# A four-layer conditional residual stack: the sums for the shared products moved to earlier tiles, the first pair begun on tiles still in SBUF, and several roundings put in another order

## The chip, the core and the metric

The kernel runs on one core of a Trainium2 chip. TensorE (PE in the rows) multiplies into PSUM, VectorE (DVE) and ScalarE (ACT) work on PSUM and SBUF, and SyncE (SP) issues nearly all transfers. The metric is device microseconds of one execution; lower is better. The profiled execution's own time and span are what the rows below belong to.

## The reference, cut to what matters

Eight samples of 512 tokens by 256 channels pass through four residual layers, each `x = x + layer(x)`.

```python
x = x + einsum('bnt,bot->bno', x, einsum('bg,got->bot', cond, weight * mask)) + bias     # a mixed matrix per sample
up, gate = x @ wu[e].T + bu[e], x @ wg[e].T + bg[e]                                      # one expert, e = argmax(cond)
x = x + (silu(up) * gate) @ wd[e].T + bd[e]                                              # 512 hidden units
x = x + sum_k w_k * (gelu(x @ G[e_k]) * (x @ U[e_k])) @ D[e_k]                           # two experts, 1024 hidden units each
      + (gelu(x @ Gs) * (x @ Us)) @ Ds                                                   # and one shared expert for all samples
x = x + x @ W_base.T + b_base + 2 * sum_e cond_e * (x @ A_e.T) @ B_e.T                   # low-rank adapted linear
```

Everything is float32. The kernel forms each product in three passes over halves of the operands (`three_passes`): a rounded part, called hi, and the rest, called lo, of weights and of activations. ACT makes the hi part (a copy that rounds), DVE makes the lo part (a subtraction).

## The kernel before

**Stages.** A prologue builds the mixed matrices from 16 rows of `mix_w`, loads sample 0 (`x0`) and applies the first layer to it. Then come the eight samples of the second layer, four tiles of 128 hidden units each. Then the third and fourth layer together: `own_walk(b)` does sample b's two experts, 16 tiles of 128 hidden units, 18 products each (12 into `ps_first` and `ps_second`, then 6 that go down into `ps_out` or `ps_mix`). `pair_walk(p)` does the shared expert for the samples a = 2p and b = 2p+1 together, in 8 tiles. The order is own 0, own 1, pair 0, own 2, pair 1, own 3, own 4, pair 2, own 5, own 6, pair 3, own 7.

**A tile of a pair.** Four products for two samples are had from seven (the code's p1, p5, p2, p6, p3, p7, p4, in this order, three matmuls each). The weights for them (`sides`, and `downs` for the way down) are combined once, on tiles 13 to 28 of samples 0 and 1 counted through, stored to HBM by `keep_shared` and read back by `load_pair`, two tiles of `sides` and three of `downs` at a time. The activations for them (`tx`) are four sums of x of the two samples: `make_tx` on DVE forms one, `split_tx` rounds it on ACT (`tx_hi`) and one tile later on DVE (`tx_lo`). The list `steps` in `own_walk` says after which tile each of the four is formed. p1 of a pair's first tile waits for all four, for `sides`, for the input of sample b and for the gelu of the last tiles.

ACT takes three results from the `ps_first` bank between products (`keep`: after p1, p6 and p7; PE's p6, p7 and p4 each wait for the one ahead) and one from `ps_second` after p5. It then rounds the two hidden tiles of the tile ahead, side 1 and side 0 (`split_pair_hidden`), DVE makes their lo parts, and PE takes them down between this tile's products (`pair_down`, 12 matmuls). So a tile is 33 matmuls; the first of a pair is 27, since it takes down only the last own tile.

**What sets the order.** Each engine has one queue, in the order in which the code calls; semaphores hold an instruction until what it needs is done, and everything behind it on its engine waits with it. On SP too: `load_pair` stands in one list with the loads of expert weights, and its wait for p4 or for the stores holds the loads behind it.

Names in the rows: L579 to L581 are the matmuls of the pair's products, L454 to L456 those of the others; L1129 is every lo part; L1281 is the hidden tile of own work, L971 its hi part; L859 is the hi part of a tile of weights (`ring_hi`); L1188 forms a `tx`, L888 its hi part; L891 is every `keep`; L900 is the hi part of a pair's hidden tile and L1200 the product that makes that tile; L1268 adds a layer's result to x; L1070 is the hi part of the first weight tile in the prologue.

Of the kernel before, what the change touches and what calls it, by code (L numbers as in the profile page):

```python
# [25 lines left out]
GEGLU_TILES = 1024 // P  # L26
# [13 lines left out]
WARMING = 6  # L40

# [17 lines left out]
T_ORDER = (T1, T2, T4, T3)  # L59
PREPARE_FROM = 13  # L60


# [20 lines left out]
def mixed_in(b):  # L83

    return 2 if b < 2 else b + 1


# [54 lines left out]
def build(nc, x_in, params_in, eye_in, mix_w_in, mask_in, swiglu_w_in, swiglu_bias_in, geglu_w_in,  # L142
          shared_w_in, base_in, lora_a_in, lora_b_in, out):
    with ExitStack() as ctx:
# [181 lines left out]
        def _(sp):  # L326
# [11 lines left out]
            load_mask(0)  # L338
            load_mix_w(3)
            for c in range(CT):  # L340
                sp.dma_start(x[:, 0, c, :], x_in[0, :, c, :]).then_inc(x0_landed[c], 16)
            load_mask(1)
            load_mix_w(4)
            load_mix_w(5)

# [55 lines left out]
            def load_pair(pair, start, end):  # L401
                for t in range(start, end):
                    g = first_tile_of_pair(pair) + t

                    if g == 0:
# [5 lines left out]
                    sp.dma_start(sides[:, g % 2].bitcast(F32), sides_kept[t]).then_inc(sides_landed[g % 2], 16)  # L411

                    wait(sp, pair_down_done[0], g - 2)
                    sp.dma_start(downs[:, g % 3].bitcast(F32), downs_kept[t]).then_inc(downs_landed[g % 3], 16)

# [6 lines left out]
            load_geglu(1, 0, 8)  # L422
            load_geglu(2, 0, 2)
            load_pair(0, 0, 2)
            load_geglu(2, 2, 4)
            load_pair(0, 2, 8)
            for pair in range(1, PAIRS):
# [23 lines left out]
        def _(pe):  # L451
# [94 lines left out]
            def pair_down(g, side, m):  # L546

                pair, t = divmod(g, GEGLU_TILES)
                if m == 0:
                    pe.wait_ge(pair_lo_done[side], g + 1)  # L550
                    pe.wait_ge(downs_landed[g % 3], 16 * (g // 3 + 1))
                start = side == 1 and pair > 0 and t == 0
# [13 lines left out]
            def pair_tile(pair, t):  # L566
# [22 lines left out]

                pe.wait_ge(sides_landed[g % 2], 16 * (g // 2 + 1))  # L590
                if t == 0:
# [180 lines left out]
        def _(act):  # L772
# [130 lines left out]
            def pair_tile(pair, t):  # L903
                g = first_tile_of_pair(pair) + t
                prior = 1 if pair == 0 else 2 * pair
                chain, fifth_bank = ps_first[:, t % 2, :], ps_second[:, 0, :]

                act.wait_ge(p1_done, g + 1)
                if t < 2:
# [7 lines left out]
                if t > 0:  # L917
                    split_pair_hidden(g - 1, 1)
                    split_pair_hidden(g - 1, 0)
# [64 lines left out]
            def walk(layer, b, parity):  # L984
                for j in range(TILES[layer]):
# [9 lines left out]
                    split_hidden(layer, b, j)  # L995
                    if layer == SWIGLU and is_at(b, 0) and j == 0:
                        for c in range(CT):
                            keep_first_input(c)
                    coming = ahead(layer, b, parity, j, 2)
                    if coming:  # L1000
                        split_weights(*coming)
                    if layer == SWIGLU and j == 0 and not is_at(b, LAST):
# [3 lines left out]
            def own_walk(b):  # L1006
                pair = b // 2
                steps = (1, 4, 7, 10) if b == 0 else (3, 9, 13, 14) if b % 2 == 0 else ()
                for j in range(TILES[GEGLU]):
# [20 lines left out]
                    if b == 2 and j == 7:  # L1030
                        split_mix_x(1, 1)
                    if b > 0 and j == 12:
                        split_mix_w(1, 0 if b == 1 else b)
# [29 lines left out]
            first_mix_w(0)  # L1063
            copy_own(2)
            first_mix_x(0)
            first_mix_x(1)
            copy_own(3)
            copy_own(4)
# [18 lines left out]
        def _(dve):  # L1087
# [235 lines left out]
            def walk(layer, b, parity):  # L1323
                for j in range(TILES[layer]):
# [12 lines left out]
                    if coming:  # L1337
                        split_weights(*coming)
                    if layer == SWIGLU and is_at(b, LAST) and j == 0:
                        normalise()  # L1340
# [9 lines left out]
            def own_walk(b):  # L1350
                pair = b // 2
                steps = (1, 4, 7, 10) if b == 0 else (3, 9, 13, 14) if b % 2 == 0 else ()
                for j in range(TILES[GEGLU]):
# [7 lines left out]
                    if j == 0:  # L1361
                        if b == 0:
                            add_out(SWIGLU, LAST)
                        if b == 2:
                            add_out(GEGLU, 0)
                        if b > 1:
                            add_out(GEGLU, b - 1)
                    coming = ahead(GEGLU, b, b % 2, j, 2)
                    if coming:
                        split_weights(*coming)  # L1370
                    if j - 1 in steps:
                        split_tx(pair, steps.index(j - 1))
# [24 lines left out]
                    if b > 2 and b != LAST and j == 5:  # L1397
                        add_mix(1, b - 1)
                    if b > 0 and j == 12:
                        split_mix_w(1, 0 if b == 1 else b)  # L1400
# [57 lines left out]
            first_mix_w(0)  # L1458
            first_mix_x(0)
            dve.wait_ge(mask_landed[1], 16)  # L1460
            mask_first(2)
            first_mix_x(1)
            mask_first(3)
# [81 lines left out]
```

## Time and profile before

| | |
|---|---|
| median of 3 runs | 998.18 us (996.54 to 998.21) |
| profiled execution | 997.61 us, of which the span from first to last instruction is 995.8 us |
| granted clock, mean | 0.988 |
| PE / DVE / ACT busy | 98% / 67% / 54% of the span |
| chain that ended last | PE 86%, DVE 7%, ACT 3%, issue 2%, DMA 1%, ACT's queue 1% |
| DMA | 125.46 MB, 126 GB/s mean |

A matmul's record is longer than its share of the pipeline, so PE's busy time says little. What counts is the distance between the starts of two matmuls, and the idle time in square brackets at the end of a row of the timeline, with what ended it.

### The profile page before, as it was taken

The page shows a single profiled execution, that of the slowest core. Times are in us where ns is not written, and L with a number is a line of the kernel's source. Part 1 is how long each engine was busy: PE and PEld are TensorE (multiplying, and loading weights), DVE is VectorE, ACT ScalarE, POOL GpSimd, SP SyncE. Part 2 cuts the span into 40 slices and gives each one's busy share as a digit, 9 for nine tenths or more (in the row PEclk, how much of TensorE's full clock was granted, in tenths as well). Part 3 has the DMA queues.
Part 4 walks back from the last instruction along what each step waited for, and adds up shares of the span by engine and source line. Part 5 has one row for each costly group of instructions (what it writes and reads, how often), then busy time and mean ns, then how long its engine had stood idle before and what let it go on. Part 6 is the DMA issues. An engine that isn't in the chain of part 4 may idle for free.

```text
span 995.8 us, 12288 instructions
## 1 busy us (share of the span) xinstructions
PE 973.8 (98%) x4228; PEld 789.3 (79%) x4228; DVE 666.7 (67%) x1010; ACT 532.8 (54%) x875; POOL 0.2 (0%) x4
## 2 busy tenths in 40 slices
PE   8999999999998999989999999989999999899998
PEld 7888888888776777867788888867888888677886
DVE  6888887778885567764566666745566667555655
ACT  6555555555555655545654554555545545466443
POOL 0000000000000000000000000000000000000000
PEclk9999999999999999999999999989999999899999
DMA  9522222224756431343403223524232225243111
GB/s 351 213 76 96 67 93 95 96 71 183 272 219 253 159 112 64 114 182 111 173 35 116 96 95 116 190 95 143 80 116 87 83 107 192 78 147 123 64 32 43
DMA packets 30205, 125.46 MB, mean 126 GB/s; under 512 B 4416, under 2 KB 5312, under 8 KB 30144
## 3 DMA queue, kind: packets, MB, share of 16 engines
q1 hardware_dynamic: 26832, 112.84, 31.8%
q10 hardware_dynamic: 3312, 11.85, 3.3%
q8 instruction: 34, 0.56, 0.2%
q14 instruction: 27, 0.22, 0.1%
HBM read 111.04 MB, written 13.63 MB: 125 GB/s over the span
## 4 chain that ended last, share of the span: by engine, by line
PE 86%; DVE 7%; ACT 3%; issue 2%; DMA 1%; ACTq 1%; SPq 0%
PE ps_first L454 6%; PE ps_first L455 6%; PE ps_first L456 6%; PE ps_second L455 6%; PE ps_second L456 6%; PE ps_second L454 6%; PE ps_out L454 6%; PE ps_out L455 6%; PE ps_out L456 6%; PE ps_mix L454 5%; PE ps_mix L455 5%; PE ps_mix L456 5%; PE ps_first L579 3%; PE ps_first L580 3%; PE ps_first L581 3%; DVE ring_lo L1129 2%
## 5 line engine op out<-in xcount | busy, mean ns | idle before, releaser
L1129 DVE TENSOR_TENSOR hidden_lo<-hidden,hidden_hi 128x512 fp32r<-128x512 f32 x224 | 154.4, 691 | 167.8 <-ACT hidden_hi L971 119.8
L971 ACT ACTIVATE hidden_hi<-hidden 128x512 fp32r<-128x512 f32 x160 | 101.1, 632 | 260.0 <-DVE hidden L1281 196.8
L1129 DVE TENSOR_TENSOR ring_lo<-raw,ring_hi 128x768 fp32r<-128x768 f32 (+1 forms) x162 | 153.2, 946 | 14.3 <-ACT ring_hi L859 9.6
L1281 DVE SCALAR_TENSOR_TENSOR hidden<-ps_second,top_w,gated 128x512 f32<-128x512 f32 x128 | 95.7, 747 | 60.0 <-PE ps_second L456 58.8
L859 ACT ACTIVATE ring_hi<-raw 128x768 fp32r<-128x768 f32 x159 | 132.2, 831 | 0.0
L960 ACT ACTIVATE gated<-ps_first 128x512 f32<-128x512 f32 x128 | 76.0, 594 | 55.9 <-PE ps_first L456 51.2
L454 PE MATMUL ps_first<-xs_hi,ring_hi 128*128 128x512 f32 x222 | 86.7, 390 | 0.3 <-DVE ring_lo L1129 0.2
L455 PE MATMUL ps_first<-xs_lo,ring_hi 128*128 128x512 f32 x222 | 86.4, 389 | 0.0
L456 PE MATMUL ps_first<-xs_hi,ring_lo 128*128 128x512 f32 x222 | 86.4, 389 | 0.0
L454 PE MATMUL ps_second<-xs_hi,ring_hi 128*128 128x512 f32 x222 | 86.4, 389 | 0.0
L456 PE MATMUL ps_second<-xs_hi,ring_lo 128*128 128x512 f32 x222 | 86.4, 389 | 0.0
L455 PE MATMUL ps_second<-xs_lo,ring_hi 128*128 128x512 f32 x222 | 86.4, 389 | 0.0
L454 PE MATMUL ps_out<-hidden_hi,ring_hi 128*128 128x512 f32 x192 | 74.9, 390 | 0.1
L455 PE MATMUL ps_out<-hidden_lo,ring_hi 128*128 128x512 f32 x192 | 74.7, 389 | 0.0
L456 PE MATMUL ps_out<-hidden_hi,ring_lo 128*128 128x512 f32 x192 | 74.7, 389 | 0.0
L891 ACT ACTIVATE hidden<-ps_first 128x512 f32<-128x512 f32 x64 | 38.3, 598 | 46.4 <-PE ps_first L581 38.1
L1200 DVE TENSOR_TENSOR hidden<-hidden,gated 128x512 f32<-128x512 f32 x64 | 41.4, 689 | 22.4 <-ACT gated L932 22.4
L454 PE MATMUL ps_mix<-hidden_hi,ring_hi 128*128 128x512 f32 x128 | 50.8, 396 | 1.0 <-DVE hidden_lo L1129 0.7
L455 PE MATMUL ps_mix<-hidden_lo,ring_hi 128*128 128x512 f32 x128 | 49.9, 390 | 0.0
L456 PE MATMUL ps_mix<-hidden_hi,ring_lo 128*128 128x512 f32 x128 | 49.9, 389 | 0.0
L454 PEld LDWEIGHTS ps_first<-xs_hi,ring_hi 128*128 128x128 f32 x222 | 41.7, 188 | 10.1 <-DVE ring_lo L1129 1.4
L456 PEld LDWEIGHTS ps_first<-xs_hi,ring_lo 128*128 128x128 f32 x222 | 41.7, 188 | 8.7
(216 smaller groups left out, 1936.8 us busy)
## 6 DMA issues: line engine op xcount, KB each, us to landing
raw<-geglu_w_in SPq DMA_DIRECT2D x64, 768.0 KB, 4.4
sides<-sides_kept SPq DMA_DIRECT2D x32, 896.0 KB, 4.6
raw<-swiglu_w_in SPq DMA_DIRECT2D x15, 768.0 KB, 4.4
downs<-downs_kept SPq DMA_DIRECT2D x32, 256.0 KB, 4.6
sides_kept<-sides ACTq DMA_DIRECT2D x8, 896.0 KB, 3.7
out<-x SPq DMA_DIRECT2D x7, 512.0 KB, 4.5
x<-x_in SPq DMA_DIRECT2D x1, 2560.0 KB, 14.1
raw<-shared_w_in ACTq DMA_DIRECT2D x6, 384.0 KB, 6.3
```

The costliest lines, as they stand in the source:

```text
L454: pe.matmul(acc, w_hi, x_hi, start=start, stop=False)
L455: pe.matmul(acc, w_hi, x_lo, start=False, stop=False)
L456: return pe.matmul(acc, w_lo, x_hi, start=False, stop=stop)
L579: pe.matmul(bank, w_hi, x_hi, start=start, stop=False, skip_group_check=onto)
L580: pe.matmul(bank, w_hi, x_lo, start=False, stop=False, skip_group_check=onto)
L859: act.activation(ring_hi[:, s % RING, :], raw_chunk[:, slot, at:at + TILE_W], ACT.Copy)\
L891: act.activation(to, bank, ACT.Copy).then_inc(kept, 1)
L960: act.activation(gated[:, j % 2, :], ps_first[:, j % 2, :], ACT.Gelu_apprx_tanh)\
L971: act.activation(hidden_hi[:, j % 2, :], hidden[:, j % 2, :], ACT.Copy).then_inc(hid_hi_done, 1)
L1129: return dve.tensor_tensor(out_lo, whole, hi.bitcast(F32), ALU.subtract)
L1200: dve.tensor_tensor(to, to, gated[:, side, :], ALU.mult).then_inc(pair_hidden_done[side], 1)
L1281: last = dve.scalar_tensor_tensor(out=to, in0=second, scalar=top_w[:, b, k:k + 1], in1=gate, op0=ALU.mult, op1=ALU.mult)
```

## The change

Five edits:

1. `steps`: for sample 2 the four sums are formed after tiles 2, 3, 9 and 13, for samples 4 and 6 after 2, 3, 9 and 10; before, all three after 3, 9, 13 and 14. Sample 0 keeps 1, 4, 7, 10.
2. Pair 0 begins with shared tiles 6 and 7, the last two combined, whose `sides` and `downs` are still in SBUF, and then loads 0 to 5. Its first two tiles wait for DVE's lo parts of these weights instead of a landing, and two `sides` and two `downs` loads go.
3. In a tile of a pair (from its second on), ACT rounds side 1 of the hidden tile ahead before the keeps of p1 and p5 instead of behind them.
4. Single moves: on sample 1 the hi and lo part of a mixing matrix go from tile 12 to 13; on sample 2's first tile DVE makes a weight tile's lo part between the two additions to x instead of behind both; in the second layer's first tile ACT rounds a weight tile ahead of `keep_first_input`, and on its last sample DVE's `normalise` comes one tile later.
5. Prologue: `x0` is loaded behind the last pieces of `mix_w` and `mask`; a copy on ACT goes ahead of the rounding of x, and a masking on DVE ahead of x's lo part; 8 instead of 6 small matmuls keep PE at work while it waits.

```diff
@@ edit 2: pair 0 begins on tiles that are still in SBUF
+KEPT = 2
+def tile_at(g):
+    pair, t = divmod(g, GEGLU_TILES)
+    return t if pair else (t - KEPT) % GEGLU_TILES
+def sides_loads(g):
+    return g // 2 + 1 - KEPT // 2
...
-                pe.wait_ge(sides_landed[g % 2], 16 * (g // 2 + 1))
+                if g < KEPT:
+                    pe.wait_ge(shared_lo_done, GEGLU_TILES - KEPT + g + 1)
+                else:
+                    pe.wait_ge(sides_landed[g % 2], 16 * sides_loads(g))
...
-            load_geglu(2, 0, 2)
-            load_pair(0, 0, 2)
-            load_geglu(2, 2, 4)
-            load_pair(0, 2, 8)
+            load_geglu(2, 0, 4)
+            load_pair(0, KEPT, 8)
@@ edit 3, pair_tile on ACT
+                if t > 0:
+                    split_pair_hidden(g - 1, 1)
                 act.wait_ge(p1_done, g + 1)
...
                 if t > 0:
-                    split_pair_hidden(g - 1, 1)
                     split_pair_hidden(g - 1, 0)
@@ edit 1, own_walk on ACT and on DVE
-                steps = (1, 4, 7, 10) if b == 0 else (3, 9, 13, 14) if b % 2 == 0 else ()
+                steps = {0: (1, 4, 7, 10), 2: (2, 3, 9, 13)}.get(b, (2, 3, 9, 10) if b % 2 == 0 else ())
@@ edit 4
-                    if b > 0 and j == 12:
+                    if b > 0 and j == (13 if b == 1 else 12):
                         split_mix_w(1, 0 if b == 1 else b)
...
-                        if b == 2:
-                            add_out(GEGLU, 0)
                         if b > 1:
-                            add_out(GEGLU, b - 1)
+                            add_out(GEGLU, 0 if b == 2 else b - 1)
                     coming = ahead(GEGLU, b, b % 2, j, 2)
                     if coming:
                         split_weights(*coming)
+                    if b == 2 and j == 0:
+                        add_out(GEGLU, 1)
@@ edit 5, SP's prologue
             load_mix_w(3)
+            load_mix_w(4)
+            load_mix_w(5)
+            load_mask(1)
             for c in range(CT):
                 sp.dma_start(x[:, 0, c, :], x_in[0, :, c, :]).then_inc(x0_landed[c], 16)
-            load_mask(1)
-            load_mix_w(4)
-            load_mix_w(5)
```

DVE, the end of sample 4 before the change (the last row is the first of pair 2's first tile):

```order
L1129 TENSOR_TENSOR ring_lo<-raw,ring_hi 128x768 [waits ring_hi_done]
L1129 TENSOR_TENSOR tx_lo<-tx,tx_hi 128x512 [waits tx_hi_done]
L1188 TENSOR_TENSOR tx<-x 128x512 [waits tx_made]
L1281 SCALAR_TENSOR_TENSOR hidden<-ps_second,top_w,gated 128x512 [waits gated_done,second_done]
L1129 TENSOR_TENSOR hidden_lo<-hidden,hidden_hi 128x512 [waits hid_hi_done]
L1129 TENSOR_TENSOR ring_lo<-raw,ring_hi 128x768 [waits ring_hi_done]
L1129 TENSOR_TENSOR tx_lo<-tx,tx_hi 128x512 [waits tx_hi_done]
L1215 TENSOR_TENSOR hidden<-ps_second,hidden 128x512 [waits s1_kept,p2_done]
```

The same place in the changed kernel (lines are 20 higher there):

```order
L1149 TENSOR_TENSOR ring_lo<-raw,ring_hi 128x768 [waits ring_hi_done]
L1301 SCALAR_TENSOR_TENSOR hidden<-ps_second,top_w,gated 128x512 [waits gated_done,second_done]
L1149 TENSOR_TENSOR hidden_lo<-hidden,hidden_hi 128x512 [waits hid_hi_done]
L1149 TENSOR_TENSOR ring_lo<-raw,ring_hi 128x768 [waits ring_hi_done]
L1235 TENSOR_TENSOR hidden<-ps_second,hidden 128x512 [waits s1_kept,p2_done]
```

No `tx` is left on the last tiles of sample 4. Two of the four now stand on its tiles 2 to 4 in the changed kernel:

```order
L1208 TENSOR_TENSOR tx<-x 128x512 [waits tx_made]
L1301 SCALAR_TENSOR_TENSOR hidden<-ps_second,top_w,gated 128x512 [waits gated_done,second_done]
L1149 TENSOR_TENSOR hidden_lo<-hidden,hidden_hi 128x512 [waits hid_hi_done]
L1149 TENSOR_TENSOR ring_lo<-raw,ring_hi 128x768 [waits ring_hi_done]
L1149 TENSOR_TENSOR tx_lo<-tx,tx_hi 128x512 [waits tx_hi_done]
L1208 TENSOR_TENSOR tx<-x,tx 128x512 [waits tx_made]
L1301 SCALAR_TENSOR_TENSOR hidden<-ps_second,top_w,gated 128x512 [waits gated_done,second_done]
```

Here tile 3 carries a `tx_lo` and a `tx` on top of its three rows, where before it carried a `tx` alone. ACT, from the end of pair 2's first tile into its second, before the change (s1, s5 and s2 are the keeps of p1, p5 and p6):

```order
L932 ACTIVATE gated<-gated 128x512 [waits gate_b_done]
L936 ACTIVATE gated<-ps_first 128x512 [waits pair_hidden_done0,p4_done]
L891 ACTIVATE hidden<-ps_first 128x512 [waits pair_lo_done0,hid_lo_done,p1_done]
L891 ACTIVATE fifth<-ps_second 128x512 [waits gate_b_done,p5_done]
L900 ACTIVATE hidden_hi<-hidden 128x512 [waits pair_down_done1,down_done,pair_hidden_done1]
L900 ACTIVATE hidden_hi<-hidden 128x512 [waits pair_down_done0,down_done,pair_hidden_done0]
L891 ACTIVATE hidden<-ps_first 128x512 [waits pair_lo_done1,p6_done]
```

and in the changed kernel:

```order
L952 ACTIVATE gated<-gated 128x512 [waits gate_b_done]
L956 ACTIVATE gated<-ps_first 128x512 [waits pair_hidden_done0,p4_done]
L919 ACTIVATE hidden_hi<-hidden 128x512 [waits pair_down_done1,down_done,pair_hidden_done1]
L910 ACTIVATE hidden<-ps_first 128x512 [waits pair_lo_done0,hid_lo_done,p1_done]
L910 ACTIVATE fifth<-ps_second 128x512 [waits gate_b_done,p5_done]
L919 ACTIVATE hidden_hi<-hidden 128x512 [waits pair_down_done0,down_done,pair_hidden_done0]
L910 ACTIVATE hidden<-ps_first 128x512 [waits pair_lo_done1,p6_done]
```

Side 1's `hidden_hi`, with its wait for DVE's hidden tile, now stands ahead of the keep of p1.

## Rows read from the trace of the kernel before

**Rows 1.** The page's 40 slices, PE's granted clock in tenths

```profile
PEclk9999999999999999999999999989999999899999
```

**Rows 2.** Waits of PE: waiter, releaser, us in total, times, longest

```profile
PE ps_first L579 <- DVE tx_lo L1129: 11.7, 3, 3.9
PE ps_first L579 <- DMA sides<-sides_kept: 2.2, 1, 2.2
```

**Rows 3.** Stretches: us, busy time (instructions) by engine, granted clock, DMA

```profile
305.30:315.05 9.75, 7.50 (x25) 5.57 (x24) 3.15 (x5) 3.75 (x6) 0.00 (x0) 0.82 0.92 374
442.75:454.80 12.05, 8.15 (x26) 6.09 (x25) 3.93 (x6) 4.27 (x7) 0.00 (x0) 0.72 0.00 1
646.71:659.16 12.45, 8.55 (x26) 6.38 (x25) 3.92 (x6) 4.27 (x7) 0.00 (x0) 0.73 0.01 1
851.14:863.77 12.63, 8.73 (x25) 6.48 (x24) 3.92 (x6) 4.27 (x7) 0.00 (x0) 0.73 0.00 1
...
720.00:840.00 120.00, 120.00 (x531) 99.38 (x530) 79.60 (x107) 61.63 (x98) 0.00 (x0) 1.00 0.34 119
```

**Rows 4.** Timeline of PE where pair 2 begins: start, us, what, [idle before]

```profile
646.48 0.39 PE L456 MATMUL ps_out<-hidden_hi,ring_lo 128*128 128x512 f32 x1
650.76 0.77 PE L579 MATMUL ps_first<-xm_hi,sides 128*128 128x512 f32 x1 [3.89 <-DVE tx_lo L1129]
...
658.76 0.39 PE L456 MATMUL ps_out<-hidden_hi,ring_lo 128*128 128x512 f32 x1
659.16 0.50 PE L579 MATMUL ps_first<-tx_hi,sides 128*128 128x512 f32 x1
```

**Rows 5.** Timeline of DVE, then ACT, ahead of pair 2

```profile
645.05 0.68 DVE L1129 TENSOR_TENSOR tx_lo<-tx,tx_hi 128x512 fp32r<-128x512 f32 x1
...
649.82 0.68 DVE L1129 TENSOR_TENSOR tx_lo<-tx,tx_hi 128x512 fp32r<-128x512 f32 x1
...
648.09 0.83 ACT L859 ACTIVATE ring_hi<-raw 128x768 fp32r<-128x768 f32 x1
```

**Rows 6.** Timeline of PE, then ACT, where pair 0 begins

```profile
307.70 0.50 PE L579 MATMUL ps_first<-xs_hi,sides 128*128 128x512 f32 x1 [2.24 <-DMA sides<-sides_kept]
...
305.44 0.63 ACT L971 ACTIVATE hidden_hi<-hidden 128x512 fp32r<-128x512 f32 x1 [2.07 <-DVE hidden L1281]
305.98 0.83 ACT L859 ACTIVATE ring_hi<-raw 128x768 fp32r<-128x768 f32 x1
```

**Rows 7.** Six tiles of pair 0 as a stretch, columns as in Rows 3

```profile
319.66:365.75 46.09, 46.09 (x200) 36.27 (x198) 26.86 (x43) 27.91 (x49) 0.00 (x0) 1.00 0.43 152
```

**Rows 8.** Timeline of ACT, then DVE, in one of these tiles

```profile
324.45 0.60 ACT L891 ACTIVATE hidden<-ps_first 128x512 f32<-128x512 f32 x1 [0.76 <-PE ps_first L581]
...
325.62 1.14 ACT L900 ACTIVATE hidden_hi<-hidden 128x512 fp32r<-128x512 f32 x2
...
323.12 1.30 DVE L1200 TENSOR_TENSOR hidden<-hidden,gated 128x512 f32<-128x512 f32 x2 [0.70 <-ACT gated L932]
326.28 0.69 DVE L1129 TENSOR_TENSOR hidden_lo<-hidden,hidden_hi 128x512 fp32r<-128x512 f32 x1 [1.86 <-ACT hidden_hi L900]
```

**Rows 9.** Timeline of DVE in pair 1, from its first tile to its second

```profile
456.24 1.30 DVE L1200 TENSOR_TENSOR hidden<-hidden,gated 128x512 f32<-128x512 f32 x2 [0.70 <-ACT gated L932]
```

**Rows 10.** Timeline of DVE in sample 4, tile 5

```profile
608.83 0.75 DVE L1281 SCALAR_TENSOR_TENSOR hidden<-ps_second,top_w,gated 128x512 f32<-128x512 f32 x1 [2.24 <-PE ps_second L456]
```

**Rows 11.** Timeline of PE at the short waits, then DVE in sample 2

```profile
23.46 0.50 PE L454 MATMUL ps_first<-xs_hi,ring_hi 128*128 128x512 f32 x1 [0.24 <-DVE ring_lo L1129]
...
159.86 0.50 PE L454 MATMUL ps_out<-hidden_hi,ring_hi 128*128 128x512 f32 x1
...
299.68 0.50 PE L454 MATMUL ps_mix<-hidden_hi,ring_hi 128*128 128x512 f32 x1 [0.68 <-DVE hidden_lo L1129]
...
380.03 0.50 PE L454 MATMUL ps_first<-xm_hi,ring_hi 128*128 128x512 f32 x1 [0.71 <-DVE ring_lo L1129]
...
383.14 0.95 DVE L1129 TENSOR_TENSOR ring_lo<-raw,ring_hi 128x768 fp32r<-128x768 f32 x1
```

**Rows 12.** Timeline of ACT in the prologue

```profile
13.21 0.85 ACT L1070 ACTIVATE ring_hi<-raw 128x768 fp32r<-128x768 f32 x1 [1.14 <-DMA raw<-swiglu_w_in]
```

More of the change, by code:

```diff
@@ L39 @@
 MIX_PIECES = ((0, 2), (2, 4), (4, 8), (8, 12), (12, 14), (14, 16))
-WARMING = 6
+WARMING = 8
 F32 = mybir.dt.float32
@@ L85, in mixed_in, with downs_loads @@
     return 2 if b < 2 else b + 1
+def tile_at(g):
[3 more added lines that the diff above has]
+    return g // 2 + 1 - KEPT // 2
+def downs_loads(g):
+    return g // 3 + 1 - (g % 3 < KEPT)
 def first_tile_of_pair(pair):
@@ L403, in load_pair @@
                     g = first_tile_of_pair(pair) + t
-                    if g == 0:
+                    if g == KEPT:
                         for i in range(2):
@@ L410, in load_pair @@
                     wait(sp, p4_done, g - 1)
-                    sp.dma_start(sides[:, g % 2].bitcast(F32), sides_kept[t]).then_inc(sides_landed[g % 2], 16)
+                    sp.dma_start(sides[:, g % 2].bitcast(F32), sides_kept[tile_at(g)])\
+                      .then_inc(sides_landed[g % 2], 16)
                     wait(sp, pair_down_done[0], g - 2)
-                    sp.dma_start(downs[:, g % 3].bitcast(F32), downs_kept[t]).then_inc(downs_landed[g % 3], 16)
+                    sp.dma_start(downs[:, g % 3].bitcast(F32), downs_kept[tile_at(g)])\
+                      .then_inc(downs_landed[g % 3], 16)
             def store(b):
@@ L550, in pair_down @@
                     pe.wait_ge(pair_lo_done[side], g + 1)
-                    pe.wait_ge(downs_landed[g % 3], 16 * (g // 3 + 1))
+                    if g >= KEPT:
+                        pe.wait_ge(downs_landed[g % 3], 16 * downs_loads(g))
                 start = side == 1 and pair > 0 and t == 0
@@ L995, in walk @@
                     split_hidden(layer, b, j)
+                    coming = ahead(layer, b, parity, j, 2)
+                    if coming:
+                        split_weights(*coming)
                     if layer == SWIGLU and is_at(b, 0) and j == 0:
@@ L998, in walk @@
                             keep_first_input(c)
-                    coming = ahead(layer, b, parity, j, 2)
-                    if coming:
-                        split_weights(*coming)
                     if layer == SWIGLU and j == 0 and not is_at(b, LAST):
@@ L1064, in _ @@
             copy_own(2)
+            copy_own(3)
             first_mix_x(0)
             first_mix_x(1)
-            copy_own(3)
             copy_own(4)
@@ L1338, in walk @@
                         split_weights(*coming)
-                    if layer == SWIGLU and is_at(b, LAST) and j == 0:
+                    if layer == SWIGLU and is_at(b, LAST) and j == 1:
                         normalise()
@@ L1351, in own_walk @@
                 pair = b // 2
-                steps = (1, 4, 7, 10) if b == 0 else (3, 9, 13, 14) if b % 2 == 0 else ()
+                steps = {0: (1, 4, 7, 10), 2: (2, 3, 9, 13)}.get(b, (2, 3, 9, 10) if b % 2 == 0 else ())
                 for j in range(TILES[GEGLU]):
@@ L1398, in own_walk @@
                         add_mix(1, b - 1)
-                    if b > 0 and j == 12:
+                    if b > 0 and j == (13 if b == 1 else 12):
                         split_mix_w(1, 0 if b == 1 else b)
@@ L1458, in _ @@
             first_mix_w(0)
-            first_mix_x(0)
             dve.wait_ge(mask_landed[1], 16)
             mask_first(2)
+            first_mix_x(0)
             first_mix_x(1)
```

## The prediction

> **What bounds the kernel now.** I read the slices of the page first, then PE's waits, then the stretches around the long ones, and last the timelines of the three engines there. The reader is to see in [rows 1] a PE that runs at its upper clock level nearly throughout, with two slices that dip. [rows 2] say where PE stands still for long: three times 3.9 us for the lo part of a `tx`, once 2.2 us for `sides`. These are the starts of the four pairs, and the lower clock belongs to them: over the stretches of [rows 3] the granted clock is 0.82, 0.72, 0.73 and 0.73, while the long own stretch behind them stands at 1.00. So the kernel is bound by PE's row of matmuls, and what is to be had is what PE does not spend on it.
>
> The unit is taken from the last row of [rows 3]: 120 us for 531 matmuls, 530 from start to start, so 0.2265 us each at the upper level (2.4 GHz). A matmul that follows a wait shows 0.50 us in place of 0.39 [rows 4], so each wait costs 0.11 us on top of its length.
>
> **Edit 1, the sums of pairs 1 to 3.** Each stretch of [rows 3] runs from the end of the last own product to the start of p4 in the pair's first tile. In it lie 24 matmuls (p1, p5, p2, p6, p3, three down, p7, three down), which at 0.2265 take 5.44 us. p4 also waits for the keep of p7: 658.76 to 659.16 is 0.40 in place of 0.23, so 0.17 [rows 4], and this wait stays, since only three matmuls stand between p7 and p4 in a first tile. That makes 5.61 us without the stall. The stretches took 12.05, 12.45 and 12.63, so the stalls cost 6.44, 6.84 and 7.02, together 20.3 us. Of each, 4.05 is idle time and the rest is matmuls at the lower level (1.2 GHz) behind it.
>
> What is late next? The last `tx_lo` of sample 2 now stands behind its tile 14, where the last but one stood; the equal one before pair 2 ended at 645.05 + 0.68 = 645.73, and PE's last own product ends at 646.71 [rows 4, 5]. On samples 4 and 6 it is three tiles earlier still. `sides` came long before, since its load waits only for the pair ahead. ACT, rid of a `tx_hi` on the last tile, rounds the last hidden tile and a weight tile before the keep of p1; that weight tile ended at 648.09 + 0.83 = 648.92 behind the `tx_hi` of 0.61 [rows 5], and DVE's late `tx` and `tx_lo` had held the hidden tile by another 0.6. So about 647.7, the keep 0.60 later at 648.3, and p6 would come at 646.71 + 9 x 0.2265 = 648.75. It fits, with 0.4 to spare. I take the whole 20.3; the bound below is a wait like the one at pair 0 (next), the one above 20.8, if the 0.17 goes too.
>
> The sums are not free: two more rows of 0.68 (a `tx` or its lo part, [rows 5]) fall on tiles 2 to 4 of three samples, 1.36 us each. Their cover is the time in which PE does a mixing product of 12 matmuls and DVE waits for it, 2.24 us at tile 5 of sample 4 [rows 10]. Behind a late `tx` on DVE stand the hidden tile and the next weight tile's lo part, and PE waits for both. If the cover is gone it costs 3 x 1.36 = 4.1 us; I take nothing.
>
> **Edit 2, pair 0.** The landing at 307.70 no longer counts [rows 6], nor do the matmuls at the lower level behind it. But ACT is late there: its hi part of the last hidden tile starts at 305.44, the weight tile ends at 305.98 + 0.83 = 306.81 [rows 6], the keep of p1 at 307.41, and p6 waits for it. From there 15 matmuls to p4, 3.40, and 0.11 and 0.17: p4 at 311.09 against 315.05 [rows 3]. That is 3.96 us. The move of the mixing matrix (edit 4) takes most of the 0.68 us at 299.68 away [rows 11], and is eaten by this same wait, since ACT's time does not depend on it; it is in the 3.96. The load of the third tile's `sides` comes after p4 of the first, some 4.6 us in flight by the page's DMA list, while the next tile alone takes 7.5: hidden.
>
> **Edit 3, the tiles of a pair.** Six tiles took 46.09 us, 7.68 each [rows 7]; 33 matmuls at 0.2265 are 7.47. The 0.21 is the wait for side 1's lo part: DVE makes it at 326.28, when ACT has at last rounded it at 325.62 behind two keeps, though the tile itself was there at 323.78 and ACT idled 0.76 before the first keep [rows 8]. With the rounding (0.6) in that idle time the lo part is a microsecond earlier and the keep is not late. For the third to eighth tile of four pairs, 24 tiles, 5.0 us gained. On the second tile of each pair it goes the other way: the first tile has six matmuls fewer, so the hidden tile comes at 456.24 + 0.68 = 456.92 [rows 9], the rounding ends at 457.55, the keep at 458.15, and p6 would be there at 454.80 + 0.11 + 12 x 0.2265 = 457.63 (454.80 from [rows 3]). A wait of 0.5 and 0.11 takes the place of 0.21: 4 x 0.4 = 1.6 lost. Net 3.4; bounds: 6 (no such loss) and -2 (the wait of a tile only moves and the second tiles lose).
>
> **Edits 4 and 5.** At 23.46 PE waited 0.24 past a matmul's end, which is 0.40 past its turn, and 0.11: with the weight tile ahead of two keeps, 0.5 gained [rows 11]. At 159.86, where `normalise` stood in the way, 0.35 [rows 11]; the bounds are none and twice this together. At 380.03 the wait of 0.71 goes, but DVE's next weight tile still ends at 383.14 + 0.95 = 384.09, and PE, that without the wait would come 0.9 us earlier, came there at 380.03 + 0.11 + 18 x 0.2265 = 384.22 [rows 11]. So the gain ends one tile later: I take 0, bounds 0 and 0.9. In the prologue ACT waits 1.14 us for the first weight tile and gets it at 13.21 [rows 12]. No byte moves past that load, so what x and `mix_w` exchange ahead of it is hidden: 0, bounds -0.5 and 0.5 (half that wait either way).
>
> **The sum.** 20.3 + 4.0 + 3.4 + 0.5 + 0.35 = 28.5 us. Against the profiled execution's 997.61 that gives 969.1 us. The median of the runs shown, 998.18, lies 0.57 above it, within their spread.
>
> **A rule against it.** In every pair here the lower level followed 2 to 4 us of idle PE, and at the waits of under 1 us in [rows 11] the slices show no dip [rows 1]; so I count its cost to the stall. The Trainium skill, "TensorE: Matmul & The Clock Gate", Part 1, says that the same kernel shows 6, 11 or 14 slow matmuls according to the phase at which it starts. By that rule, as an estimate with the same 0.2 us for a slow matmul, four stalls cost 5 to 11 us in other executions, where the sum here holds 9.9, and the gain would be 24 to 30. The three times before differ by 1.7 us, which speaks for the middle of this.
>
> **Rivals.**
> - *The wait moves on.* p6 waits for ACT at pairs 1 to 3 as at pair 0 (0.75 each), and inside a tile the wait goes to the keep, so edit 3 gives nothing: 2.3 + 3.4 back, 974.8. For it: ACT has a hidden tile's and a weight tile's rounding ahead of the first keep of a pair [rows 6]. Against it: the 0.4 to spare above, and ACT's idle 0.76 [rows 8].
> - *The lower clock is not the stall's.* The sum's parts at the lower level, 2.4 + 2.8 + 3.0 and 1.7 at pair 0 (stretch less 5.61 less idle), stay: 979.0. Against it: outside the pairs' starts the last stretch of [rows 3] and the tiles of [rows 7] stand at 1.00.
> - *DVE becomes the bound early in samples 2, 4 and 6*, cover gone: 973.2. For it: sample 2 has its two additions there as well. Against: 2.24 us idle [rows 10].
> - *Slower.* Side 1's rounding stands at the head of ACT's queue in 28 tiles, and everything behind it waits if DVE's hidden tile is late. The place is the keep of p1 and with it p6. The rounding would end at 324.41, the keep at 325.05 and p6 is due about 0.7 after that, so up to 0.7 late costs nothing; from 1.6 us late the loss of 28 x 0.9 eats the other 25 us, and at 2.0 the time would be 997.6 - 25.1 + 28 x 1.3 = 1008.9. In [rows 8] the tile is on time with nothing to spare but also nothing that delays it; in a second tile it is late by 0.5, once a pair.
> - *The change doesn't do what it says*, as a `tx` held by something I have not seen: then pairs 1 to 3 keep up to 20 us, near 989.
>
> **How the numbers follow.** The forecast 0.71, its own range 966.5 to 972.5. The wait moves on 0.13, the clock 0.05, DVE 0.05, the change doesn't do it 0.03, slower 0.03. The range reaches from 966 (the upper bounds of edits 3 and 4) to 976, which takes in the first and third rival and leaves out some 0.15. What a measurement of this kernel can tell from no change is about 0.2%, 2 us: all but the slower case lie beyond it on the fast side. So faster 0.955, the same 0.015, slower 0.03.
>
> **What the profile after would show.** Right: no wait of PE for `tx_lo` or `sides` in its list; the granted clock at 1.00 in the four stretches, each 5.6 us long, pair 0's about 6.4; tiles of a pair 7.5 us apart but the second, which waits 0.5 us for a keep at p6; at the start of sample 2 a wait of PE for a weight tile that has moved one tile on. Wrong: a lower clock with no stall ahead of it, a p6 that waits in every tile, or hidden tiles of samples 2, 4 and 6 that PE waits for at tiles 2 to 5.

## The result, and the profile after

The changed kernel takes **969.87 us** (median of 4 runs, 969.16 to 970.01) against 998.19 (4 runs, 996.54 to 998.32): a ratio of 0.9719, 95% interval 0.9702 to 0.9735. The profiled execution took 970.01 us with a span of 968.2, the one before 997.61 with 995.8. So both the time and the span of the profiled execution fell by 27.6 us.

The page's engines and PE's clock in 40 slices, to set against [rows 1]:

```profile
PE 960.2 (99%) x4232; PEld 788.0 (81%) x4232; DVE 671.3 (69%) x1010; ACT 532.3 (55%) x875; POOL 0.2 (0%) x4
...
PEclk9999999999999999999999999999999999999999
```

The two dips are gone. PE's longest waits (waiter, releaser, us in total, times, longest), to set against [rows 2]:

```profile
PE ps_first L595 <- ACT hidden L910: 1.8, 5, 0.5
PE ps_mix L724 <- DVE hidden L1115: 1.0, 1, 1.0
PE ps_mix L672 <- ACT wm_hi L1065: 0.6, 1, 0.6
PE ps_first L469 <- DVE ring_lo L1149: 0.4, 1, 0.4
```

Neither `tx_lo` nor `sides` is in PE's list. The five waits in the first line are for keeps on ACT: one in pair 0's first tile, one in the second tile of each of the four pairs. The stretches that answer to [rows 3] and [rows 7] (same columns), from PE's first pair product to p4 of the first tile; the last one is six tiles of pair 0:

```profile
304.37:310.81 6.44, 5.93 (x25) 4.24 (x24) 3.70 (x6) 3.53 (x6) 0.00 (x0) 1.00 0.00 2
437.79:443.40 5.61, 5.60 (x26) 4.32 (x24) 3.03 (x4) 3.35 (x6) 0.00 (x0) 1.00 0.02 3
634.56:640.17 5.61, 5.60 (x26) 4.32 (x24) 3.03 (x4) 3.27 (x6) 0.00 (x0) 1.00 0.01 3
831.36:836.97 5.61, 5.60 (x26) 4.32 (x24) 3.03 (x4) 3.27 (x6) 0.00 (x0) 1.00 0.01 3
314.94:359.82 44.88, 44.88 (x199) 37.16 (x198) 27.82 (x42) 28.41 (x49) 0.00 (x0) 1.00 0.46 163
```

Pairs 1 to 3 begin in 5.61 us each, at the upper clock level. Pair 0 takes 6.44, and six tiles 44.88 in place of 46.09. PE's timeline shows what is left (start, us, engine, line, operation, idle before), to set against [rows 4] and [rows 11]:

```profile
23.31 0.39 PE L469 MATMUL ps_first<-xs_hi,ring_hi 128*128 128x512 f32 x1
...
171.66 0.47 PE L469 MATMUL ps_out<-hidden_hi,ring_hi 128*128 128x512 f32 x1
...
173.11 0.48 PE L469 MATMUL ps_first<-xs_hi,ring_hi 128*128 128x512 f32 x1
...
185.64 0.50 PE L469 MATMUL ps_out<-hidden_hi,ring_hi 128*128 128x512 f32 x1
...
298.80 0.50 PE L469 MATMUL ps_mix<-hidden_hi,ring_hi 128*128 128x512 f32 x1
...
304.37 0.39 PE L595 MATMUL ps_first<-xs_hi,sides 128*128 128x512 f32 x1
...
306.18 0.39 PE L597 MATMUL ps_second<-xs_hi,sides 128*128 128x512 f32 x1
307.07 0.50 PE L595 MATMUL ps_first<-tx_hi,sides 128*128 128x512 f32 x1 [0.50 <-ACT hidden L910]
...
379.13 0.50 PE L469 MATMUL ps_first<-xm_hi,ring_hi 128*128 128x512 f32 x1 [0.40 <-DVE ring_lo L1149]
...
634.33 0.39 PE L471 MATMUL ps_out<-hidden_hi,ring_lo 128*128 128x512 f32 x1
634.56 0.39 PE L595 MATMUL ps_first<-xm_hi,sides 128*128 128x512 f32 x1
...
642.80 0.39 PE L597 MATMUL ps_second<-xm_hi,sides 128*128 128x512 f32 x1
643.50 0.50 PE L595 MATMUL ps_first<-tx_hi,sides 128*128 128x512 f32 x1 [0.32 <-ACT hidden L910]
```

Pair 2 follows the own product after 0.23 us, as if nothing began there. A wait that is left is seen twice, as a gap and as 0.50 in place of 0.39. At 643.50 PE comes 0.70 after the matmul ahead, where 0.23 is the step: 0.47 lost. ACT's timeline of one pair tile and DVE's answer to [rows 8]:

```profile
327.51 0.63 ACT L919 ACTIVATE hidden_hi<-hidden 128x512 fp32r<-128x512 f32 x1 [0.18 <-DVE hidden L1220]
328.09 0.60 ACT L910 ACTIVATE hidden<-ps_first 128x512 f32<-128x512 f32 x1
328.77 0.60 ACT L910 ACTIVATE fifth<-ps_second 128x512 f32<-128x512 f32 x1
...
326.79 1.29 DVE L1220 TENSOR_TENSOR hidden<-hidden,gated 128x512 f32<-128x512 f32 x2 [0.70 <-ACT gated L952]
328.18 0.69 DVE L1149 TENSOR_TENSOR hidden_lo<-hidden,hidden_hi 128x512 fp32r<-128x512 f32 x1
```

The rounding now stands ahead of the keeps. The lo part starts 1.39 us after DVE began on the two tiles (326.79 to 328.18), where it was 3.16 in [rows 8].

### The profile page after: what moved, and what is told of

Its sections match the earlier page's. It is cut to its first block, busy times and chain, and to the rows that moved or that the text cites. A ratio compares the mean times of both kernels' runs of the same rounds, so it can differ in the third digit from the quotient of the medians.

```text
span 968.2 us, 12285 instructions
## 1 busy us (share of the span) xinstructions
PE 960.2 (99%) x4232; PEld 788.0 (81%) x4232; DVE 671.3 (69%) x1010; ACT 532.3 (55%) x875; POOL 0.2 (0%) x4
## 4 chain that ended last, share of the span: by engine, by line
PE 87%; DVE 7%; ACT 3%; issue 2%; ACTq 1%; SPq 1%; DMA 1%; DVEq 0%
PE ps_first L469 7%; PE ps_first L470 7%; PE ps_first L471 7%; PE ps_second L469 6%; PE ps_second L470 6%; PE ps_second L471 6%; PE ps_out L469 6%; PE ps_out L471 6%; PE ps_out L470 6%; PE ps_mix L469 5%; PE ps_mix L471 5%; PE ps_mix L470 5%; PE ps_first L595 3%; PE ps_first L597 3%; PE ps_first L596 3%; DVE ring_lo L1149 2%
## 5 line engine op out<-in xcount | busy, mean ns | idle before, releaser
L1246 DVE TENSOR_TENSOR gated<-gated,fifth 128x512 f32<-128x512 f32 x32 | 22.2, 692 | 43.3 <-ACT gated L910 43.3
```

## Experiments

The first lines of each edit name the kernel that it starts from; after is the changed kernel.

**1. Edit 1 undone.** After, with the old steps of the sums on ACT and DVE:

```diff
-steps = {0: (1, 4, 7, 10), 2: (2, 3, 9, 13)}.get(b, (2, 3, 9, 10) if b % 2 == 0 else ())
+steps = (1, 4, 7, 10) if b == 0 else (3, 9, 13, 14) if b % 2 == 0 else ()
```

> The changed kernel with edit 1 alone undone (steps 3, 9, 13, 14 for samples 2, 4 and 6). Theory, the late sums and the lower clock behind them are the bulk of the gain: 969.9 + 20.3 = 990.2 us, three waits of PE for tx_lo of about 3.9 us and the clock at half behind each. Rival, the lower clock is not the stall's: 969.9 + 12.2 = 982. Rival, another edit frees most of it: under 980.

Measured: 988.04 us (987.34 to 988.59), ratio to before 0.9897 (0.988 to 0.9915). One of PE's waits, the three stretches (PE's first turn to p4; columns as in Rows 3) and the start of pair 1 in this kernel:

```profile
PE ps_first L595 <- DVE tx_lo L1149: 11.7, 3, 3.9
```

```profile
437.04:448.35 11.31, 7.40 (x25) 5.55 (x25) 3.93 (x6) 4.27 (x7) 0.00 (x0) 0.85 0.01 1
639.50:651.87 12.37, 8.46 (x25) 6.34 (x25) 3.94 (x6) 4.27 (x7) 0.00 (x0) 0.72 0.01 1
843.02:854.38 11.36, 7.46 (x25) 5.59 (x24) 3.93 (x6) 4.27 (x7) 0.00 (x0) 0.85 0.01 1
```

```profile
441.10 0.77 PE L595 MATMUL ps_first<-xm_hi,sides 128*128 128x512 f32 x1 [3.90 <-DVE tx_lo L1149]
...
443.79 0.63 PE L595 MATMUL ps_second<-xm_hi,sides 128*128 128x512 f32 x1
444.22 0.46 PE L596 MATMUL ps_second<-xm_lo,sides 128*128 128x512 f32 x1
```

The three stalls are back, as long as before. But the clock is back at the upper level sooner at two of them: granted 0.85 in place of 0.72 and 0.73. Less 5.61 the stretches cost 5.70, 6.76 and 5.75, together 18.2 where before they cost 20.3, and 988.04 less 969.87 is 18.17. (The profiled execution itself, 987.34, is 17.3 above after's; its prologue ended 0.7 earlier, see experiment 5.) Counted in the two timelines, the matmuls of over 0.54 us behind the stalls were 11, 13 and 14 before and 7, 13 and 8 here. That is ten fewer, at some 0.2 us each the 2 us by which the expectation was off. So the idle part of a stall is the code's, and the slow part behind it changes between executions.

**2. Edit 2 undone.** After, with no tiles kept (KEPT = 0) and the old order of loads around pair 0:

```diff
-            load_geglu(2, 0, 4)
-            load_pair(0, KEPT, 8)
+            load_geglu(2, 0, 2)
+            load_pair(0, 0, 2)
+            load_geglu(2, 2, 4)
+            load_pair(0, 2, 8)
```

> The changed kernel with edit 2 alone undone: pair 0 loads all eight tiles back. Theory: PE waits for sides again, about 2.9 us, since the landing does not move while PE comes earlier, and runs at the lower clock behind it: 969.9 + 3.8 = 973.7. Rival, ACT is late there anyway and hides the landing: within 0.5 us of 969.9.

Measured: 972.02 us (971.5 to 973.39), ratio 0.9733 (0.9716 to 0.9751). PE's wait, then the start of pair 0, in the profiled execution, which was the slowest of the four (973.39):

```profile
PE ps_first L597 <- DMA sides<-sides_kept: 2.3, 1, 2.3
```

```profile
304.43:314.28 9.85, 7.52 (x26) 5.58 (x25) 3.80 (x6) 3.75 (x6) 0.00 (x0) 0.83 0.93 383
```

9.85 against 6.44 is 3.4 us, which is what this execution lost against after's (973.39 to 970.01), and near the 3.96 that was forecast together with the mixing matrix. The median is only 2.15 us slower: the other three executions took 1.2 to 1.9 us less than this one. Their granted clock over the whole run is 1.000 where this one's is 0.998, so it is the matmuls at the lower level behind the stall that they were mostly spared. How long they stood still is not on record.

**3. Edit 3 undone.** After, with both roundings of a pair tile behind both keeps:

```diff
                 if t > 0:
-                    split_pair_hidden(g - 1, 1)
...
                 keep(fifth[:, :], fifth_bank, s5_kept)
                 if t > 0:
+                    split_pair_hidden(g - 1, 1)
                     split_pair_hidden(g - 1, 0)
```

> The changed kernel with edit 3 alone undone (both sides rounded behind the keeps). Theory: the third to eighth tile of each pair lose 0.2 us each and the second tiles win 0.36 back: 969.9 + 24 x 0.2 - 4 x 0.36 = 973.3. Rival, the wait inside a tile only moves: 969.9.

Measured: 973.25 us (973.2 to 973.49), ratio 0.9748 (0.9731 to 0.9765). PE at p6 of the second tile, then at p7 of two tiles behind each other, here and in after:

```profile
313.42 0.39 PE L595 MATMUL ps_first<-tx_hi,sides 128*128 128x512 f32 x1
...
323.32 0.39 PE L595 MATMUL ps_first<-tx_hi,sides 128*128 128x512 f32 x1
...
331.00 0.39 PE L595 MATMUL ps_first<-tx_hi,sides 128*128 128x512 f32 x1
```

```profile
323.81 0.39 PE L595 MATMUL ps_first<-tx_hi,sides 128*128 128x512 f32 x1
...
331.29 0.39 PE L595 MATMUL ps_first<-tx_hi,sides 128*128 128x512 f32 x1
```

A tile takes 7.68 here and 7.48 in after. The second tile's p6 doesn't wait here (0.39, no gap). So both signs of edit 3 are as forecast, and its 3.38 us is the forecast's 3.4.

**4. The stall filled.** Before, with 17 matmuls that nobody reads, put into the bank that p1 overwrites, while PE waits at the start of pairs 1 to 3:

```diff
+                if t == 0 and pair > 0:
+                    pe.wait_ge(gated_done, tile_no(GEGLU, prior, TILES[GEGLU] - 2 + t) + 1)
+                    for _ in range(17):
+                        pe.matmul(chain, sides[:, g % 2, 0, 0:P], a_hi[:, 0, :], start=True, stop=True)
```

> The kernel before, with 17 matmuls of 128x512 put into the stall at the start of pairs 1 to 3; they write the bank that p1 overwrites, so no result changes. 17 x 0.2265 = 3.85 us fit into 4.05 us of idle time. Theory, the clock falls because PE idles: the matmuls behind the stall run at the upper level and 8.1 us are gained, 998.2 - 8.1 = 990.1, with no wait of PE taken away. Rival, the lower clock belongs to the place and not to the idling: 998.2.

Measured: 990.68 us (990.5 to 991.46), ratio 0.9921 (0.9904 to 0.9939); before in the same comparison 998.92 (996.16 to 999.46). The three stretches:

```profile
444.41:455.00 10.59, 10.58 (x46) 8.25 (x45) 4.62 (x7) 4.45 (x8) 0.00 (x0) 1.00 0.01 2
646.07:656.70 10.63, 10.62 (x46) 8.28 (x45) 4.62 (x7) 4.49 (x8) 0.00 (x0) 1.00 0.00 0
847.76:858.40 10.64, 10.63 (x46) 8.29 (x45) 4.63 (x7) 4.49 (x8) 0.00 (x0) 1.00 0.00 0
```

These stretches begin with the 17 matmuls and run on a little past p4, which starts at 454.06, 655.71 and 857.41. Up to p4 they are 9.65, 9.64 and 9.65 us, so 2.40, 2.81 and 2.98 shorter than in [rows 3], together 8.2. The lo part of `tx` comes as late as ever, yet with work in the gap the clock stays at 1.00, and the medians too differ by 8.2. That is the 2.4 + 2.8 + 3.0 which the prediction had put down to the lower level behind these stalls. The rival "the lower clock is not the stall's" is out.

**5. Edit 5 undone.** After, with x loaded ahead of the mask and the last pieces of `mix_w`, 6 warming matmuls, and the old order of the prologue's copies:

```diff
-            load_mix_w(4)
-            load_mix_w(5)
-            load_mask(1)
             for c in range(CT):
                 sp.dma_start(x[:, 0, c, :], x_in[0, :, c, :]).then_inc(x0_landed[c], 16)
+            load_mask(1)
+            load_mix_w(4)
+            load_mix_w(5)
```

> The changed kernel with edit 5 alone undone (x0 loaded ahead of mix_w's last pieces, 6 small matmuls, the two moves on ACT and DVE). Theory, the first weight tile's landing bounds the prologue either way: within 0.5 us of the changed kernel's 969.9. Rival, the edit helps: 970.5 or more. Rival, it costs (in the trace after, PE began the second layer's first products 0.25 us later than before): 969.4 or less.

Measured: 970.67 us (970.35 to 971.04), ratio 0.9727 (0.9714 to 0.974), so 0.8 us slower than after by the medians, with no overlap of the two sets of times, which come from different comparisons. ACT's first weight tile, here and in after:

```profile
14.15 0.84 ACT L1090 ACTIVATE ring_hi<-raw 128x768 fp32r<-128x768 f32 x1
```

```profile
13.47 0.84 ACT L1090 ACTIVATE ring_hi<-raw 128x768 fp32r<-128x768 f32 x1 [0.54 <-DMA raw<-swiglu_w_in]
```

In this execution ACT reaches the tile after it has landed, in after it still waits 0.54 for the load; before, with the prologue that is put back here, it waited 1.14 and got it at 13.21 [rows 12]. So two executions of one prologue differ by more than the edit is worth, and no pair of traces can price it. All of them together bear the medians out: the second layer's first product into `ps_out` starts between 21.24 and 22.03 us in the eleven profiled executions with edit 5, and at 21.70 (before), 22.61 (here) and 23.22 (experiment 4) in the three without it, on average 0.75 later. Which of the moves in edit 5 gives this was not settled.

**6. Second tiles.** After, with the early rounding from the third tile on only:

```diff
-                if t > 0:
+                if t > 1:
                     split_pair_hidden(g - 1, 1)
...
                 keep(fifth[:, :], fifth_bank, s5_kept)
+                if t == 1:
+                    split_pair_hidden(g - 1, 1)
```

> The changed kernel, but in the second tile of each pair side 1 is rounded behind the two keeps as before; the third to eighth keep the new order. Theory, the head of ACT's queue delays the keep of p1 there alone: the wait of 0.48 and 0.11 at p6 goes, one of 0.2 at the down product comes back, 4 x 0.36 = 1.4 us faster, 968.5. Rival, the next keep is late instead: 969.9.

Measured: 968.12 us (967.81 to 968.23), ratio 0.97 (0.9687 to 0.9713). That is 1.75 us below after, a little more than the 1.4 expected; in PE's rows each pair gains 0.46. PE's waits for a keep fell from five to one:

```profile
PE ps_first L595 <- ACT hidden L910: 0.5, 1, 0.5
```

**7. Pair 0's wait, moved.** Experiment 6, and sample 1's last rounding of a weight tile on ACT put behind the keep of p1 in pair 0's first tile:

```diff
-                    if coming:
+                    if coming and not (b == 1 and j == TILES[GEGLU] - 1):
                         split_weights(*coming)
...
                 keep(hidden[:, t % 2, :], chain, s1_kept)
+                if g == 0:
+                    split_weights(*ahead(GEGLU, 1, 1, TILES[GEGLU] - 1, 2))
```

> As the one with the second tiles, and at the end of sample 1 ACT rounds the last weight tile behind the keep of p1 of pair 0's first tile instead of ahead of it. Theory, p6 of pair 0 waits for that keep alone (0.66 and the restart): 0.7 us more, 967.8. Rival, DVE's lo part of that weight tile, now later, holds the next hidden tile of the pair: no better than the one with the second tiles.

Measured: 967.84 us (967.3 to 968.21), ratio 0.9699 (0.9685 to 0.9712). Against experiment 6, in the same comparison, that is 0.28 us by the medians, where 0.7 was expected. That the time is the expected 967.8 all the same is luck: experiment 6 had come out 0.4 below its own expectation. A new wait shows why:

```profile
PE ps_second L595 <- ACT fifth L910: 0.3, 1, 0.3
```

The wait for one keep became a wait for the next (p3 for the keep of p5). In PE's rows p6 comes 0.75 us earlier than in experiment 6, and p3 loses 0.53 of that again.

**8. Behind both keeps.** The same rounding one place further on:

```diff
                 keep(fifth[:, :], fifth_bank, s5_kept)
+                if g == 0:
+                    split_weights(*ahead(GEGLU, 1, 1, TILES[GEGLU] - 1, 2))
```

> The changed kernel with both shifts of ScalarE's order: from the second tile on of the two-tile rule (as in t2_second_tile), and sample 1's last rounding of a weight tile on ScalarE moved behind both keeps of pair 0's first tile. Theory (ScalarE's queue ahead of a keep is all that pair 0's first tile waits for): p6's wait of 0.66 + 0.11 us goes, and so does the 0.3 us that p3 took in its place in b1_best: 968.12 - 0.77 = 967.4 us. Rival (VectorE's half of the same weight tile holds the pair's hidden tile back instead): 968.1 us or more, with a wait on VectorE in pair 0's first tile.

> b2_best again, on the same chip as b3_best_single_moves, as what that is compared with: 967.4 us.

Measured: 967.42 us (967.04 to 967.47), ratio 0.9698 (0.9682 to 0.9713), and the second time 967.20 (967.13 to 967.22), ratio 0.9698 (0.9685 to 0.9711). No wait of PE for a keep is left in its list. This is the fastest version, 2.4 to 2.7 us below after; it is called the best version from here on (b2_best in the expectations).

**9. The sums earlier still.** After, with all four steps at tiles 1 to 4 in samples 2, 4 and 6:

```diff
-steps = {0: (1, 4, 7, 10), 2: (2, 3, 9, 13)}.get(b, (2, 3, 9, 10) if b % 2 == 0 else ())
+steps = (1, 4, 7, 10) if b == 0 else (1, 2, 3, 4) if b % 2 == 0 else ()
```

> The changed kernel with the sums of samples 2, 4 and 6 formed after tiles 1, 2, 3 and 4. Theory, the cover on DVE is the wait at tile 5 and some 0.9 us a tile; with four sums in a row it runs out, in sample 2 first, where two additions and an input's lo part stand on tiles 0 and 1: 1 to 2.5 us slower, 971 to 972.4. Rival, the cover is larger than read from the rows: 969.9. Rival, DVE is the bound: over 975.

Measured: 970.92 us (970.53 to 971.03), ratio 0.9728 (0.9715 to 0.9742), just under the range expected. In PE's rows some 0.5, 0.2 and 0.4 us are lost at three places of sample 2, at 386.37, 387.89 and 411.42, and next to nothing in samples 4 and 6. The first of them:

```profile
386.37 0.50 PE L469 MATMUL ps_out<-hidden_hi,ring_hi 128*128 128x512 f32 x1 [0.25 <-DVE hidden_lo L1149]
```

So the cover on DVE early in a sample carries the two operations that the change put there, and in samples 4 and 6 carries more; in sample 2 it is used up, as DVE has two additions there as well.

**10. Edit 4 undone**, alone and in the best version. After, then the best version, with the roundings and additions that were moved one by one put back (two of the places, both on ACT):

```diff
-                    coming = ahead(layer, b, parity, j, 2)
-                    if coming:
-                        split_weights(*coming)
                     if layer == SWIGLU and is_at(b, 0) and j == 0:
                         for c in range(CT):
                             keep_first_input(c)
+                    coming = ahead(layer, b, parity, j, 2)
+                    if coming:
+                        split_weights(*coming)
...
-                    if b > 0 and j == (13 if b == 1 else 12):
+                    if b > 0 and j == 12:
```

> The changed kernel with the single moves (edit 4) undone, the roundings moved one by one on the samples' own stretches. Theory (what the traces of before and after differ by at these places): 0.41 at 23.46, 0.35 to 0.4 at 159.86, less 0.26 given back at 185.93, and at 299.68 nothing, since pair 0's p6 waits for ScalarE anyway: 0.5 to 0.8 us slower than the changed kernel, 970.4 to 970.7 us. Rival A (299.68's 0.6 us counts in full): 971.2 us or more. Rival B (pair 0's waits take up all of it): 969.9 us.

> b2_best with the single moves (edit 4) undone. In u4_single_moves these moves cost only 0.2 us, while its trace ran 0.83 us behind the changed kernel's at 299 us (without the prologue's 0.21). Theory (pair 0's p6 wait took that up, since it hangs on ScalarE): in this order there is no such wait, so the 0.83 us count in full: 967.42 + 0.8 = 968.2 us, and PE reaches pair 0 and leaves its first tile by the same amount late. Rival (a wait further on, in sample 2, takes it up): 967.4 to 967.7 us.

Measured: 970.07 us (969.61 to 970.26), ratio 0.9724 (0.9708 to 0.974), so 0.2 from after where 0.5 to 0.8 was expected; and 968.37 (967.66 to 968.51), ratio 0.9708 (0.9695 to 0.9721), so 1.17 above the second time of experiment 8, taken on the same chip. PE around pair 0's start, with edit 4 undone alone, then in the best version, then in the best version as it is:

```profile
299.84 0.50 PE L469 MATMUL ps_mix<-hidden_hi,ring_hi 128*128 128x512 f32 x1 [0.68 <-DVE hidden_lo L1149]
...
307.26 0.39 PE L597 MATMUL ps_second<-xs_hi,sides 128*128 128x512 f32 x1
307.51 0.50 PE L595 MATMUL ps_first<-tx_hi,sides 128*128 128x512 f32 x1
```

```profile
299.85 0.50 PE L469 MATMUL ps_mix<-hidden_hi,ring_hi 128*128 128x512 f32 x1 [0.68 <-DVE hidden_lo L1153]
...
307.50 0.39 PE L595 MATMUL ps_first<-tx_hi,sides 128*128 128x512 f32 x1
```

```profile
298.61 0.50 PE L469 MATMUL ps_mix<-hidden_hi,ring_hi 128*128 128x512 f32 x1
...
306.23 0.42 PE L595 MATMUL ps_first<-tx_hi,sides 128*128 128x512 f32 x1
```

With the edit undone alone PE is 0.42 us behind after just ahead of the first of these rows, 1.04 behind at it (299.84 to 298.80) and 0.44 behind at p6 (307.51 to 307.07). In after it waits there for ACT, and ACT's last hidden tile of sample 1 comes only 0.44 earlier (305.16 and 305.60 in the two timelines). So this wait takes up the 0.6 gained at 299.68 and lets the earlier gains through, as the expectation had it. The best version has no such wait, and its 1.24 us at the first row, 0.12 of them from the prologue, are 1.27 at p6 and 1.17 in the time. So what is gained ahead of a wait counts only as far as the engine waited for comes earlier too.

That the lone run cost 0.2 and not 0.5 has smaller reasons. Of the gains at 23.46 and 159.86, which are 0.9 in its rows, 0.4 is lost again by 187 us, more than the 0.26 allowed for. Of what passes p6 another 0.17 goes by the end, a little at a time. And 0.2 is a difference of two medians from sets of times that span 0.65 and 0.85 us; PE's rows give 0.33 without the prologue. (The 0.21 that the second expectation took off for the prologue is not in the rows: the product named in experiment 5 starts at 21.89 here and at 21.95 in after.)

## Why the prediction was right, and where a term missed

The forecast was 969.1 us (966 to 976) and the median is 969.87. Its sum, term by term, as the same matmuls stand in the two traces:

| term | forecast, us | trace, us |
|---|---|---|
| starts of pairs 1 to 3 | 6.44 + 6.84 + 7.02 = 20.3 | 12.05, 12.45 and 12.63 less 5.61 each = 20.3 |
| pair 0 with the mixing matrix | 3.96 | p4 315.05 to 310.81 = 4.24, less 0.26 gained ahead of it = 3.98 |
| third to eighth tiles | 5.0 | 1.18 + 1.18 + 1.25 + 1.25 = 4.86 |
| second tiles | -1.6 | -0.40 - 0.43 - 0.46 - 0.45 = -1.74 |
| 23.46 and 159.86 | 0.5 + 0.35 | 0.56 + 0.37 |
| lost again between 161 and 187, not foreseen | 0 | -0.42 |
| sample 2 (380.03 and what follows) | 0 | -0.06 |
| prologue | 0 | -0.25 |
| sum | 28.5 | 27.6, as by the spans |

- **Edit 1.** Its step held to the last digit, and the reason behind it too: 5.61 us is 24 matmuls at 0.2265 and the 0.17 at p4. No wait took the stall's place. ACT's keep of p1 left PE room in pairs 1 to 3, and no operation of DVE early in samples 2, 4 and 6 came late (experiment 9 shows how near sample 2 is). Experiments 1 and 4 split it into the wait and the lower clock behind it, and leave no rival. That it is worth 20 us holds for the profiled execution of before; in the execution of experiment 1 it was 18.2.
- **The rule against it.** Before, 8 matmuls were slow at pair 0 and 11, 13 and 14 at the other pairs; in experiment 1 it was 7, 13 and 8. The Trainium skill, "TensorE: Matmul & The Clock Gate", Part 1, says that one kernel shows 6, 11 or 14 of them, according to the phase at its start; the traces show 7 to 14 behind stalls in the middle of the kernel. It shows in the times as well. Over the comparisons before took between 993.96 us, at a granted clock of 0.993 over the whole run, and 999.46, at 0.988; within one comparison its times span 1.7 to 4.4 us. The ten sets of times of kernels without such a stall span 0.1 to 0.9. So the profiled time less a sum is a forecast for one execution, good to some 3 us either way here.
- **Edit 2.** Right in size and in what comes next: p6 waits for ACT at 307.07, the 6.44 us was forecast as "about 6.4". The size is that of one execution again: undone, it costs 3.4 us in the profiled execution and 2.15 by the medians.
- **Edit 3.** Both signs came as forecast, net 3.1 in the traces and 3.4 when undone.
- **Edit 4 is a term that missed.** The forecast took 0.85 us through to the end; undone, it cost 0.2 by the medians and 0.33 in PE's rows. At their places the gains were as forecast, 0.56 and 0.37. But PE then comes late at 171.66, 173.11 and 185.64, where it does not wait or waits less in the kernel before, and 0.42 is gone by 187 us: the forecast looked for no wait behind these two. Pair 0's wait for ACT took up the gain at 299.68, as it had said (experiment 10).
- **At 380.03** the wait moved on, as forecast. Of the 1.0 us gained there 0.3 goes in the same tile, at 377.06, and 0.7 at 379.13, a gap of 0.40 behind DVE's next weight tile.
- **The prologue is the other.** It was put at 0, within 0.5 either way, because the first weight tile's landing was to bound it; undone, edit 5 costs 0.8 by the medians. In experiment 5 ACT reaches that tile after it has landed, so what lies ahead of the landing is not hidden every time. The -0.25 of the table is the luck of two executions: before's is the earliest of its three prologues.
- **The whole.** The sum is 0.9 too large, by edits 3 and 4 and the prologue of this execution, and the time came within the forecast's own narrow range all the same. Undone one at a time the edits cost 18.2, 2.2, 3.4, 0.2 and 0.8 us, together 24.7 of the 28.3 between the medians. By estimate some 2 us of the rest are the matmuls at the lower level that experiment 1 has fewer of, and some 1.2 those of experiment 2.
- **The rivals.** "The wait moves on" came true only where the forecast already had it (pair 0, second tiles). "The lower clock is not the stall's" is out by experiment 4, and "DVE becomes the bound" came near in sample 2 alone (experiment 9). The slower case, ACT's queue held by a late rounding, happened at its 0.47 us in the second tiles and nowhere else; experiment 6 takes it out.

## What to carry to other kernels

Price the start of a stage by its stretch, from the last product of the stage ahead to a point behind the disturbance, and subtract what the same matmuls take at the steady step: here that gave 20.3 us, and held to the digit between the two profiled executions. A stall's price has a part that the code sets and a part at the lower clock that changes from execution to execution; only the first can be forecast from one trace. And a gain ahead of a wait is not a gain until the engine waited for moves too, so small moves are worth making in the order in which the waits behind them go: edit 4 gave 0.2 us with pair 0's wait in place and 1.17 without it. What differs by less than executions of one kernel do, as the prologue here, can't be priced from a pair of traces.

## What was not expected of the hardware

The number of matmuls at the lower level behind a stall of the same 3.9 us ran from 7 to 14 (experiment 1 and before). Filling most of the gap with matmuls of no use was enough to keep the clock at 1.00 (experiment 4). The place of a single instruction of 0.83 us on a queue made a wait of 0.50 us ahead of two keeps, another of 0.26 between them and none behind both (after, experiments 7 and 8).
